# Second norm's root multiplied in ahead of the up projections, with a new order of all engines

**Trace summary.** One profiled execution on the slowest core, in us unless ns is written; L12 is line 12 of the kernel. 1 busy time (PEld: TensorE's weight loads), 2 busy tenths in 40 slices (PEclk: granted clock), 3 DMA queues, 4 the chain that ended last, 5 costly groups with the idle time before them and its releaser, 6 DMA issues.

```text
span 271.2 us, 7671 instructions; the slowest of 8 cores (270.1 to 271.2 us)
## 1 busy us (share of the span) xinstructions
PE 253.7 (94%) x2646; PEld 176.7 (65%) x2646; DVE 231.4 (85%) x585; ACT 192.5 (71%) x354; POOL 162.9 (60%) x182
## 2 busy tenths in 40 slices
PE   8979899998999999999999999999999999998785
PEld 8735676576676577576667667567567567566564
DVE  5798988998998998998998998998998998897624
ACT  6758578588588588588578578678678677678532
POOL 6779393586386387387387377378378377457000
PEclk9999999999999999999999999999999999999999
DMA  6944625805624714723824634823733712303200
GB/s 151 281 147 109 163 84 127 193 17 126 148 80 98 191 49 112 172 69 86 180 73 99 162 92 93 167 75 79 174 101 82 201 56 69 89 4 74 66 10 12
DMA packets 18039, 29.58 MB, mean 109 GB/s; under 512 B 3024, under 2 KB 5328, under 8 KB 18000
## 3 DMA queue, kind: packets, MB, share of 16 engines
q1 hardware_dynamic: 17712, 28.95, 43.1%
q10 hardware_dynamic: 288, 0.13, 0.2%
HBM read 17.14 MB, written 0.13 MB: 64 GB/s over the span
## 4 chain that ended last, share of the span: by engine, by line
PE 58%; DVE 12%; issue 6%; ACT 5%; POOL 3%; ACTq 0%; DVEq 0%; POOLq 0%
PE proj L1324 21%; PE turn L1310 12%; PE mix L1403 8%; PE ffn L1425 7%; PE score L1371 4%; PE score L1358 2%; ACT gate L636 2%; DVE gate L951 2%; POOL rcos L436 1%; DVE hT L977 1%; POOL qkr L443 1%; DVE root L816 1%; DVE peak L879 1%; PE stats L1434 1%; ACT L630 1%
## 5 line engine op out<-in xcount | busy, mean ns | idle before, releaser
L1324 PE MATMUL proj<-wqkv,x_attn 128*128 128x512 f32 x144 | 76.7, 617 | 2.0 <-ACT sq L560 0.5
L436 POOL TENSOR_TENSOR rcos<-rcos,rsin 128x512 f32<-128x512 f32 x24 | 30.5, 1272 | 27.6 <-DVE rsin L857 21.3
L452 POOL TENSOR_TENSOR rsin<-q_raw,tables 128x512 f32<-128x512 f32 x24 | 30.5, 1271 | 22.3 <-ACT q_raw L567 22.3
L459 POOL TENSOR_TENSOR rcos<-rcos,rsin 128x512 f32<-128x512 f32 x24 | 30.5, 1272 | 14.3 <-DVE root_h L820 11.3
L560 ACT ACTIVATE sq<-proj 128x512 f32<-128x512 f32 x48 | 28.2, 599 | 11.4 <-PE proj L1324 6.8
L848 DVE TENSOR_TENSOR rcos<-proj,tables 128x512 f32<-128x512 f32 x48 | 33.0, 688 | 3.6 <-ACT sq L560 2.1
L1310 PE MATMUL turn<-ident,qkr 128*128 128x128 f32 x192 | 30.1, 280 | 2.1 <-POOL qkr L443 0.9
L834 DVE TENSOR_REDUCE ssum<-sq 128x16 f32<-128x1024 f32 x24 | 29.2, 1217 | 3.0 <-ACT sq L560 2.7
L466 POOL TENSOR_TENSOR qkr<-rcos,rnorm 128x512 f32<-128x512 f32 x24 | 25.0, 1043 | 10.5 <-issue 8.4
L1403 PEld LDWEIGHTS mix<-v,pT 128*32 128x32 f32 x768 | 19.8, 109 | 17.5 <-ACT pT L610 10.3
L443 POOL TENSOR_TENSOR qkr<-rcos,rnorm 128x512 f32<-128x512 f32 x24 | 25.0, 1042 | 10.1 <-issue 7.4
(11 more groups left out here) (118 smaller groups left out, 482.9 us busy)
## 6 DMA issues: line engine op xcount, KB each, us to landing
wqkv<-in_Wqkv_dram SPq DMA_DIRECT2D x36, 256.0 KB, 5.2
v<-vn SPq DMA_DIRECT2D x72, 128.0 KB, 2.4
wo<-in_Wo_dram SPq DMA_DIRECT2D x12, 256.0 KB, 5.2
v<-vn SPq DMA_DIRECT2D x36, 64.0 KB, 2.0
w<-in_W_dram SPq DMA_DIRECT2D x6, 342.0 KB, 5.7
w<-in_W_dram SPq DMA_DIRECT2D x6, 192.0 KB, 6.0
rotary<-in_rotary_dram SPq DMA_DIRECT2D x2, 160.0 KB, 6.5
rotary<-in_rotary_dram SPq DMA_DIRECT2D x2, 128.0 KB, 4.8
```

The lines of the kernel that those rows point to most:

```text
L436: nc.gpsimd.tensor_tensor(rcos[:, h, K], rcos[:, h, K], rsin[:, h, K], ALU.add).then_inc(k_added[h], 1)
L452: nc.gpsimd.tensor_tensor(halves(rsin[:, h, Q]), halves(q_raw[:, h])[:, :, ::-1, :], rotary_table(u, Q, 1), ALU.mult).then_inc(q_rotated_s ...
L459: nc.gpsimd.tensor_tensor(rcos[:, h, Q], rcos[:, h, Q], rsin[:, h, Q], ALU.add).then_inc(q_added[h], 1)
L1324: nc.tensor.matmul(proj_bank[h if i == V else i][:, :], x_attn[:, tokens(u)], wqkv[:, layer(u) % 2, h, i], start=True, stop=True).then_inc ...
```

**Old kernel.**

| | before |
|---|---|
| time, median of 3 runs | 274.61 us (273.79 to 274.83) |
| time of the profiled execution | 273.13 us |
| its span, slowest core | 271.2 us |
| span over the 8 cores | 270.1 to 271.2 us |
| TensorE (PE) busy | 253.7 us, 94% |
| VectorE (DVE) busy | 231.4 us, 85% |
| ScalarE (ACT) busy | 192.5 us, 71% |
| GpSimd (POOL) busy | 162.9 us, 60% |
| chain that ended last | PE 58%, DVE 12%, issue 6%, ACT 5%, POOL 3% |
| granted TensorE clock | 1.000 on every core |

**Reference program.**

```python
def ffn_layer(x, g, bln, W1, b1, W2, b2):
    mu = x.mean(-1, keepdims=True)
    var = ((x - mu) ** 2).mean(-1, keepdims=True)
    xn = (x - mu) / jnp.sqrt(var + 1e-05) * g + bln
    hg = xn @ W1 + b1                       # 128 -> 2 * 341
    a, gate = jnp.split(hg, 2, -1)
    return a * jax.nn.gelu(gate, approximate=False) @ W2 + b2

def attn_layer(x, Wqkv, qs, ksc, Wo):       # 16 heads of 64, windows of 32
    q, k, v = (sh(t) for t in jnp.split(x @ Wqkv, 3, -1))
    q, k = l2norm(q) * qs, l2norm(k) * ksc
    q, k = rotary(q), rotary(k)             # with scales by position
    out = local_attention(q, k, v)          # softmax over own window and the one before
    return out.transpose(0, 2, 1, 3).reshape(b, n, INNER) @ Wo

for i in range(6):
    x = attn_layer(shift_tokens(x), ...) + x
    x = ffn_layer(shift_tokens(x), ...) + x
```

**Modification.** The norm is finished ahead of the up projections. ScalarE copies the centred tokens from PSUM to a tile `xc` (`copy_centred`), and one VectorE operation multiplies the spread root in PSUM by the channel gain and by `xc` (`normed_tokens`). Gates and values come out of TensorE scaled, so `scale_channels`, `spread_out`, `scale_gates` and `scale_values` go, and GELU reads the gates from PSUM. The first down projection waits for all three GELUs, since it writes into the bank that they read. Besides, every engine gets a new order: the steps 2 to 11 are now one loop on each engine instead of a head, a loop and a tail written out, and some waits of one instruction change places. At the end the matmuls that kept TensorE busy between the norm's steps stand behind the last down projection.

```diff
+            for s in range(1, 11):
                 add_queries(s - 1, 1)
-                norm_queries(s - 1, 0)
-                inverse_root(s - 2)
...
+            def copy_centred(u):
+                if live(u):
+                    act.wait_ge(centred, u + 1)
+                    wait_unit_before(act, xnT_ready, u)
+                    nc.scalar.activation(xc[:, :], stat_bank[:, STAT], COPY).then_inc(xc_ready, 1)
...
-                    act.wait_ge(gates_scaled, u + 1)
+                    act.wait_ge(gates_done, u + 1)
                     act.wait_ge(gate_bias_ready, layer(u) + 1)
-                    nc.scalar.activation(gate[0:PART, f], gate[0:PART, f], ACT.Gelu,
+                    nc.scalar.activation(gate[0:PART, f], stat_bank[0:PART, f * (P + 1):f * (P + 1) + P], ACT.Gelu,
                                          bias=b1[0:PART, layer(u), 1, f:f + 1]).then_inc(gate_ready, 1)
...
+            for s in range(2, 12):
+                probs_out(s - 2, 1)
+                mixed_out(s - 2, 0)
+                copy_queries(s - 1, 1)
+                mixed_out(s - 2, 1)
+                square(s - 1, 1, Q)
+                square(s - 1, 1, K)
+                load_table(s - 2, ACT.Gelu)
+                square_centred(s - 2)
+                copy_centred(s - 2)
+                key_out(s - 1, 0)
+                value_out(s - 1, 0)
+                value_out(s - 1, 1)
+                query_out(s - 1, 0)
+                gelu(s - 2, 0)
+                gelu(s - 2, 1)
+                gelu(s - 2, 2)
+                load_table(s - 2, ACT.Exp)
+                query_out(s - 1, 1)
                 numerators(s - 1, 0)
                 key_out(s - 1, 1)
                 probs_out(s - 1, 0)
@@ -729,65 +712,18 @@
                 square(s, 0, Q)
                 numerators(s - 1, 1)
                 copy_queries(s, 0)
...
-            def scale_channels(u):
-                if live(u):
-
-                    dve.wait_ge(sqc_ready, u + 1)
-                    if u == 0:
-                        dve.wait_ge(loaded_vectors, 16)
-                    nc.vector.tensor_scalar(xnT[:, layer(u), 0:P], stat_bank[:, STAT], vec("ln_g", layer(u)), None,
-                                            ALU.mult).then_inc(xnT_ready, 1)
-
             def variance_eps(u):
                 if live(u):
                     dve.wait_ge(var_done, u + 1)
                     nc.vector.tensor_scalar(veps[:, :], mix_bank[:, P:P + 1], LN_EPS, None,
                                             ALU.add).then_inc(veps_ready, 1)
 
-            def by_part(bank, at):
-                return bank[0:PART, at:at + NF * (P + 1)].rearrange("p (f c) -> p f c", f=NF)[:, :, 0:P]
-
-            def spread_scale():
-                return spread[0:PART, :].rearrange("p (o c) -> p o c", o=1).broadcast_to([PART, NF, P])
-
-            def spread_out(u):
+            def normed_tokens(u):
                 if live(u):
                     dve.wait_ge(rstd_spread, u + 1)
-                    wait_unit_before(dve, gates_scaled, u)
-                    wait_unit_before(dve, values_scaled, u)
-                    nc.vector.tensor_copy(spread[:, :], mix_bank[:, 0:P]).then_inc(spread_ready, 1)
-
-            def scale_gates(u):
-                if live(u):
-                    dve.wait_ge(gates_done, u + 1)
-                    dve.wait_ge(spread_ready, u + 1)
-
-                    wait_unit_before(dve, h_ready, u * NF)
-                    nc.vector.tensor_tensor(gate[0:PART], by_part(stat_bank, 0), spread_scale(), ALU.mult).then_inc(gates_scaled, 1)
-
-            def scale_values(u):
-                if live(u):
-                    dve.wait_ge(values_done, u + 1)
-                    dve.wait_ge(spread_ready, u + 1)
-                    nc.vector.tensor_tensor(by_part(ffn_bank, VALUES), by_part(ffn_bank, VALUES), spread_scale(),
-                                            ALU.mult).then_inc(values_scaled, 1)
+                    dve.wait_ge(xc_ready, u + 1)
+                    if u == 0:
+                        dve.wait_ge(loaded_vectors, 16)
+                    nc.vector.scalar_tensor_tensor(xnT[:, layer(u), 0:P], mix_bank[:, 0:P], vec("ln_g", layer(u)), xc[:, :],
+                                                   ALU.mult, ALU.mult).then_inc(xnT_ready, 1)
...
-                    dve.wait_ge(values_scaled, u + 1)
                     dve.wait_ge(gate_ready, u * NF + f + 1)
+                    dve.wait_ge(values_done, u + 1)
                     dve.wait_ge(value_bias_ready, layer(u) + 1)
...
-            for s in range(3, 10):
-                scale_gates(s - 2)
-                scale_values(s - 2)
+
+            for s in range(2, 12):
+                inverse_norms(s - 1, 0, (2, 3))
+                normalise(s - 2, 1)
+                inverse_norms(s - 1, 0, (4, 5))
+                rotate_sin(s - 1, 1)
+                rotate_cos(s - 1, 1, K)
+                inverse_norms(s - 1, 0, (6, 7))
+                rotate_cos(s - 1, 1, Q)
+                add_attention(s - 2)
+                sum_squares(s - 1, 1)
+                variance_eps(s - 2)
+                inverse_norms(s - 1, 1, (0, 1, 2, 3, 4, 5))
+                normed_tokens(s - 2)
+                inverse_norms(s - 1, 1, (6, 7))
+                add_folded(s - 2, 1)
                 add_folded(s - 2, 0)
                 gated(s - 2, 0)
                 gated(s - 2, 1)
+                gated(s - 2, 2)
                 peaks(s - 1, 0)
-                gated(s - 2, 2)
                 below_peak(s - 1, 0)
                 add_ffn(s - 2)
                 denominators(s - 1, 0)
                 rotate_cos(s, 0, K)
                 rotate_sin(s, 0)
-                reciprocals(s - 1, 0)
                 peaks(s - 1, 1)
                 below_peak(s - 1, 1)
+                reciprocals(s - 1, 0)
                 sum_squares(s, 0)
                 normalise(s - 1, 0)
+                inverse_norms(s, 0, (0,))
                 denominators(s - 1, 1)
-                inverse_norms(s, 0, (0, 1))
+                rotate_cos(s, 0, Q)
                 reciprocals(s - 1, 1)
-                inverse_norms(s, 0, (2,))
-                rotate_cos(s, 0, Q)
-                inverse_norms(s, 0, (3,))
-                normalise(s - 1, 1)
-                rotate_cos(s, 1, K)
-                inverse_norms(s, 0, (4, 5, 6, 7))
-                rotate_sin(s, 1)
-                rotate_cos(s, 1, Q)
-                add_attention(s - 1)
-                sum_squares(s, 1)
-                inverse_norms(s, 1, (0,))
-                scale_channels(s - 1)
-                variance_eps(s - 1)
-                inverse_norms(s, 1, (1, 2, 3, 4, 5))
-                add_folded(s - 1, 1)
-                inverse_norms(s, 1, (6, 7))
-                spread_out(s - 1)
-
-            scale_gates(8)
-            scale_values(8)
-            add_folded(8, 0)
-            gated(8, 0)
-            gated(8, 1)
-            peaks(9, 0)
-            gated(8, 2)
-            below_peak(9, 0)
-            add_ffn(8)
-            denominators(9, 0)
-            reciprocals(9, 0)
-            rotate_sin(10, 0)
-            rotate_cos(10, 0, K)
-            peaks(9, 1)
-            below_peak(9, 1)
-            sum_squares(10, 0)
-            normalise(9, 0)
-            denominators(9, 1)
-            inverse_norms(10, 0, (0,))
-            reciprocals(9, 1)
-            inverse_norms(10, 0, (1,))
-            rotate_cos(10, 0, Q)
-            inverse_norms(10, 0, (2,))
-            normalise(9, 1)
-            rotate_cos(10, 1, K)
-            inverse_norms(10, 0, (3, 4, 5, 6, 7))
-            rotate_sin(10, 1)
-            rotate_cos(10, 1, Q)
-            add_attention(9)
-            sum_squares(10, 1)
-            inverse_norms(10, 1, (0,))
-            scale_channels(9)
-            variance_eps(9)
-            inverse_norms(10, 1, (1, 2, 3))
-            add_folded(9, 1)
-            inverse_norms(10, 1, (4, 5, 6))
-            spread_out(9)
-            inverse_norms(10, 1, (7,))
-            scale_gates(9)
-            scale_values(9)
-            add_folded(9, 0)
-            gated(9, 0)
-            gated(9, 1)
-            peaks(10, 0)
-            gated(9, 2)
-            below_peak(10, 0)
-            add_ffn(9)
-            denominators(10, 0)
-            rotate_sin(11, 0)
-            rotate_cos(11, 0, K)
-            reciprocals(10, 0)
-            peaks(10, 1)
-            rotate_cos(11, 0, Q)
-            below_peak(10, 1)
+                inverse_norms(s, 0, (1,))
...
+                    wait_chunk_before(pe, normed, u, h)
                 pe.wait_ge(pT_ready[h], u + 1)
                 pe.wait_ge(v_spread[t], (layer(u) + 1) * SPREADS * 16)
                 if t > 0:
                     pe.wait_ge(v_crossed, (layer(u) + 1) * CROSSES * 16)
-
-                wait_chunk_before(pe, normed, u, h)
                 if h == 0:
 
-                    at_least(pe, spread_ready, u)
+                    wait_chunk_before(pe, normed, u, h)
+
```

(177 more changed lines are left out.)

190 lines of the change are left out of this document (29 added, 161 removed).

**Forecast.** TensorE was taken to bound the steady layers. Savings of 2.5 us over ten units and about 1 us at the end, less 0.3 us at the start, gave 274.6 - 3.2 = 271.4 us, range 266.5 to 277.0.

**After the run.** The edit cost 10.5% of the run time.

The changed kernel takes 303.45 us (median, 303.02 to 307.64) against 274.72 us beside it: ratio 1.105, 95% interval 1.101 to 1.109. It is slower by a tenth.

What follows compares the result with a forecast made beforehand.

Steps and rivals of the forecast that it cites:

- TensorE bounds the steady layers: Steady layers: TensorE busy 39.80 of 41.04 us over two units, so an order can recover 0.62 us a unit.
- VectorE loses 1.4 us of work a unit: VectorE, each unit: scalings and root copy go, one pass comes; the 17 us over twelve units don't reach the end.
- The new order fills TensorE's wait: Ahead of the last down projections: TensorE's 0.37 us wait mostly goes; net 0.25 us a unit, 2.5 us over ten.
- The gate products, estimated at 0.5 us: Chain from root to GELU: products formerly hidden ahead of the root now join the chain, at 0.5 us.
- The norm itself is nearly neutral: Root to GELU: chain hardly shortens; copy 0.29 and scaling 0.56 us become one 0.35 us pass plus gate products.
- The strongest way to the other side: Up projections wait; late query copy stalls second key turn, 0.3 us a unit: 277.6 us; slower by over 0.5%: 0.22.
- The filler matmuls leave the end: End of the kernel: fillers leave the chain, where one stretch alone held 0.97 us; about 1 us saved.
- The start, 0.3 us lost: Start of the kernel: less finely interleaved, 0.3 us taken off the saving.

Runs made afterwards that it cites:

- Two tries with the work kept: Changed kernel with GpSimd's order and VectorE's first-half root places put back: 286.29 us; changed kernel with VectorE's first-half root steps alone moved: 292.50 us.

**Why the prediction was wrong.**

The prediction was 271.4 us, and the kernel takes 303.4. The main cause: the new orders put VectorE's small operations on SBUF, the steps of the head norms' inverse root, beside GpSimd's long operations that read SBUF, and there each of them waits until GpSimd's is done. What those steps lasted beyond their own length rose from 6.1 to 35.0 us over the run. With the two GpSimd operations in question (the queries' sine product and the sum of their two parts) cut to a column, every order kept, the changed kernel took 269.0 us; with them turned into fills that keep GpSimd busy but read nothing, 271.3 us. The same cut in the kernel before was worth 2.2 us. So about 32 us, more than the whole loss of 28.7, hang on this one effect.

The mechanism as the runs show it: a step on 128x16 numbers that takes 0.17 us alone takes 1.26 us beside a 1.27 us addition and ends 0.03 us behind it, and so does every delayed step. The Trainium skill, "SBUF — State Buffer", section "Who interferes with whom", says that a VectorE instruction with two SBUF inputs contends with a GpSimd instruction that reads SBUF, and not with one that only writes it, and that the one that comes second blocks until the first is done. The traces agree: beside fills of 1.11 us the two-input steps took 0.17 us, and beside the addition they lasted until it was done. The section also names tensor-scalar operations in a two-port mode as contending. The root's first operation, a tensor-scalar one, took 0.44 us instead of 0.17 beside a fill and ended 0.03 us behind it, which agrees, though no trace shows in which mode it ran. On one count the traces differ: the section has the pair of ports held for the whole instruction, but two-input steps that started inside GpSimd's power of one column, 0.55 us, took 0.17 and 0.18 us and were done before it.

Step by step:

- *TensorE bounds the steady layers, with 0.62 us a unit to gain.* Right for the kernel before. For the changed one it was taken over without a look at what the new orders put side by side. TensorE's idle time rose from 17.5 to 44.5 us of its span.
- *VectorE loses 1.4 us of work a unit, and little of it reaches the end.* The work does go: with the new norm in the old orders VectorE was busy for 217.3 us instead of 231.4, 14.1 us less where 17 were counted. In the changed kernel it is busy for 245.3, since the waits beside GpSimd count as busy. This is the step that failed: the durations of VectorE's other operations were read as fixed and the cost of their new places was put at nothing, and they grew by 28.9 us. The trace of before already held the effect. There, in nine units, a root step that starts beside GpSimd's product takes 0.45 us or more instead of 0.17 and ends 0.03 us behind it (VectorE, then GpSimd):

```profile
142.29 0.45 DVE L816 TENSOR_SCALAR root<-floored 128x16 int32<-128x16 int32 x1
```

```profile
141.66 1.05 POOL L466 TENSOR_TENSOR qkr<-rcos,rnorm 128x512 f32<-128x512 f32 x1
```

- *The new order fills TensorE's wait, 0.25 us saved a unit.* The direction holds once the contention is gone: a unit takes 19.88 us with the two GpSimd operations cut, against 20.28 with the same cut in the kernel before, and 19.99 us with the fills, against 20.43. That is 0.4 us a unit, more than the forecast. With the contention a unit takes 22.81 us. The gate products, estimated at 0.5 us in this sum, take 0.8 us (six at 0.27 us, overlapped).
- *The norm itself is nearly neutral.* Not in every order: in the old orders it cost 1.5 us a unit and the kernel took 291.9 us, since gate products and copies that had filled gaps now wait for the root and push the key copies back. Gain and loss of the norm can't be told without the order it is put into.
- *The strongest way to the other side was the late query copy ahead of the second key turn, 277.6 us, which the range to 277.0 did not even hold.* That wait didn't come up: TensorE waited 1.8 us in all in front of the turns of queries and keys. The waits were for normalise (13.1 us), for the normed tokens (10.8) and for the squares behind the keys' rotation (7.3), all behind root steps.
- *The filler matmuls leave the end, 1 us saved.* The end took 3.3 us longer instead: 11.7 us from the last centring to the end against 8.4. These are windows of the changed kernel's slowest core and of the one before (from and to, length, busy us of TensorE, its weight loads, VectorE, ScalarE and GpSimd, then granted clock, DMA share, GB/s):

```profile
290.00:295.00 5.00, 3.29 (x17) 2.68 (x16) 0.51 (x2) 2.81 (x7) 0.55 (x1) 0.81 0.01 3
295.00:301.40 6.40, 5.71 (x16) 4.04 (x16) 1.79 (x6) 0.00 (x0) 0.00 (x0) 0.61 0.04 12
```

```profile
260.00:265.00 5.00, 4.04 (x23) 2.80 (x23) 1.09 (x4) 2.36 (x4) 0.55 (x1) 1.00 0.01 3
265.00:271.20 6.20, 3.10 (x22) 2.47 (x21) 3.12 (x9) 0.99 (x3) 0.00 (x0) 1.00 0.04 11
```

  Without the fillers between the norm's steps TensorE is idle there, and the granted clock falls to the lower level (0.50, 1.2 GHz, from 295 to 299 us, after 0.91 us of work in the 2 us from 291); the six down matmuls take 1.65 instead of 0.91 us. Then the five fillers, moved to the end, run for 4.27 us behind the last product, and the last instruction of the chain of waits is one of theirs. Cores of one execution set the two parts apart. In the run with the fills on GpSimd, cores 0 and 1 work through the same end, the one at a clock of 1.00 in 8.9 us and the other in 13.1 us:

```profile
256.00:265.00 9.00, 6.64 (x34) 4.85 (x34) 2.30 (x8) 2.81 (x7) 0.55 (x1) 1.00 0.04 10
256.00:265.00 9.00, 6.57 (x26) 5.60 (x27) 2.47 (x9) 2.81 (x7) 0.55 (x1) 0.63 0.01 3
```

  So at the higher level the new end takes 0.4 us more than the old one, and on the changed kernel's slowest core the lower level costs the other 2.8 us. In none of the 24 cores of the three profiled kernels with fillers between the steps did the end take over 9.1 us; of 40 with the fillers behind, 32 took 10.1 to 13.1 us.
- *The start, 0.3 us lost.* It was 0.7 us.

What stays open is an order that carries the new norm without the contention and with all the work. Two tries with the work kept came to 286.3 and 292.5 us.

**What to carry to other kernels.**

Before costing an order, mark GpSimd's long operations that read SBUF, and see which VectorE operations fall beside them: those with two SBUF inputs, however small, lasted here until GpSimd's was done (1.26 us for 0.17), while ones that read PSUM (0.69 us) or reduce (1.22 us) kept their length and are cover. When VectorE has fewer instructions and more busy time, look for a group whose mean grew at the same shape, and lay its timeline beside GpSimd's. Matmuls that only keep TensorE busy did their work between the steps of the lone chain at the end, where the clock stayed at 1.00; behind it they only added to the time.

**What was not expected of the hardware.**

- A VectorE operation of 0.17 us lasts up to 1.29 us beside a GpSimd operation, and the trace books all of it as busy: VectorE at 81% of the span held 35 us of waiting.
- GpSimd's power of one column, 0.55 us, held no root step up: in the kernel before, two-input root steps started 0.12 and 0.33 us into it took 0.18 and 0.17 us. Its additions of 512 columns hold VectorE up to their end.
- At the end of the changed kernel, on its slowest core, the granted clock went from 1.00 (291 to 293 us) over 0.54 (293 to 295) to 0.50, the lower level, behind a stretch in which TensorE was busy for 0.91 of 2 us. The last centring was at 289.5 us. With fillers between the same steps the kernel before stayed at 1.00. Without them it was not the same on every core: in the run with the fills on GpSimd two cores of eight stayed at 1.00 to the end.
